# A third value matmul adds the low half in PSUM, and VectorE alone normalises each head

### What is the reference?

```python
q = x @ Wq;  k = context @ Wk;  v = context @ Wv        # 16 heads of 64
sim = jnp.einsum('bhid,bhjd->bhij', q, k) * SCALE
attn = jax.nn.softmax(sim, axis=-1)
out = jnp.einsum('bhij,bhjd->bhid', attn, v)
...
x = x + jnp.tanh(g_xattn[0]) * (out @ Wo + bo)          # attention of _layernorm(x)
x = x + jnp.tanh(g_ffn[0]) * ffn(_layernorm(x))
```

### What does the change do?

Step A on TensorE wrote 129 columns for each query tile: the low product in 64, the high one in 64 and the denominator in one, with two matmuls to each context tile. ScalarE copied the low columns to SBUF, VectorE took the reciprocal of the denominator and added the high columns from PSUM, and GpSimd multiplied the sum by the reciprocal. Now three matmuls to each context tile write 65 columns: the low product is added into the columns of the high one. VectorE takes the reciprocal, waits for it, and multiplies from PSUM into the place that O reads. The steps A of ScalarE and of GpSimd are gone from their lists, and nothing else is moved in any list; the buffer `o_un` and two semaphores are gone.

```diff
 def head_output():
-    return ps[:, A_BANK, 0:ST * (VW - 1)].rearrange("p (s d) -> p s d", s=ST)
+    return ps[:, A_BANK, 0:ST * (DH + 1)].rearrange("p (s d) -> p s d", s=ST)
...
# GpSimd
-                elif kind == "A":
-                    pool.wait_ge(s_afree, i + 1)
-                    if i >= 4:
-                        pool.wait_ge(s_wfull, use["O", i // 2 - 2] + 1)
-                    inv = row_inv[:, i % 2, :].unsqueeze(2).broadcast_to([P, ST, DH])
-                    g.tensor_tensor(o32[:, (i // 2) % 2, :, (i % 2) * DH:(i % 2 + 1) * DH], o_un[:, i % 2], inv,
-                                    ALU.mult).then_inc(s_normo, 1)
# ScalarE
-                elif kind == "A":
-                    act.wait_ge(s_afull, i + 1)
-                    if i >= 2:
-                        act.wait_ge(s_normo, i - 1)
-                    a.activation(o_un[:, i % 2], head_output()[:, :, 0:DH], ACT.Copy).then_inc(s_alow, 1)
# VectorE
                 elif kind == "A":
-                    dve.wait_ge(s_alow, i + 1)
-                    v.reciprocal(row_inv[:, i % 2, :], head_output()[:, :, 2 * DH])
-                    v.tensor_tensor(o_un[:, i % 2], o_un[:, i % 2], head_output()[:, :, DH:2 * DH],
-                                    ALU.add).then_inc(s_afree, 1)
+                    dve.wait_ge(s_afull, i + 1)
+                    own(v.reciprocal(row_inv[:, i % 2, :], head_output()[:, :, DH]))
+                    if i >= 4:
+                        dve.wait_ge(s_wfull, use["O", i // 2 - 2] + 1)
+                    inv = row_inv[:, i % 2, :].unsqueeze(2).broadcast_to([P, ST, DH])
+                    v.tensor_tensor(o32[:, (i // 2) % 2, :, (i % 2) * DH:(i % 2 + 1) * DH],
+                                    head_output()[:, :, 0:DH], inv, ALU.mult).then_inc(s_normo, 1)
# TensorE
                     if i >= 1:
-                        pe.wait_ge(s_afree, i)
+                        pe.wait_ge(s_normo, i)
                     for s in range(ST):
                         rows = slice(TILE_AT[s], TILE_AT[s] + P)
-                        first = s * (VW - 1)
+                        out = head_output()[:, s, :]
                         for c in range(NKT):
                             if s == 0 and c % 2 == 0:
                                 wait_exp_cut(pe, i, c // 2)
-                            mm(ps[:, A_BANK, first:first + VW - 1], e_s[:, i % 2, 0, c, rows], v_all[:, c, i, 0:VW - 1],
-                               start=(c == 0), stop=False)
-                            last = mm(ps[:, A_BANK, first + DH:first + VW - 1], e_s[:, i % 2, 1, c, rows],
-                                      v_all[:, c, i, DH:VW - 1], start=False, stop=(c == NKT - 1))
+                            mm(out, e_s[:, i % 2, 0, c, rows], v_all[:, c, i, DH:VW - 1], start=(c == 0), stop=False)
+                            mm(out[:, 0:DH], e_s[:, i % 2, 0, c, rows], v_all[:, c, i, 0:DH], start=False, stop=False)
+                            last = mm(out, e_s[:, i % 2, 1, c, rows], v_all[:, c, i, DH:VW - 1], start=False,
+                                      stop=(c == NKT - 1))
                     last.then_inc(s_afull, 1)
```

More of the change, by code:

```diff
@@ L130 @@
         norm.0 cut.wv.2 tern.0 cut.wk.0 cut.wk.2 cut.wq.0 cut.wq.2 cut.wq.3 tern.2 tern.3
-        umake.0 E.0.0 E.0.2 E.1.0 E.1.1 E.1.2 A.0 E.2.0 E.2.2 tern.4 A.1 E.3.0 E.3.1 E.3.2 E.4.1 A.2
-        tern.5 E.5.0 E.5.1 E.5.2 E.6.0 A.3 E.6.1 A.4 E.6.2 E.7.0 E.7.1 E.7.2 E.8.0 A.5 E.8.1 E.8.2 residual.0 E.9.1 A.6
-        A.7 E.9.2 tern.7 A.8 E.10.0 A.9 A.10 E.12.0 E.12.2 E.13.0 A.11 E.13.1 E.13.2 E.14.0 E.14.1 A.12 A.13 A.14 A.15
+        umake.0 E.0.0 E.0.2 E.1.0 E.1.1 E.1.2 E.2.0 E.2.2 tern.4 E.3.0 E.3.1 E.3.2 E.4.1
+        tern.5 E.5.0 E.5.1 E.5.2 E.6.0 E.6.1 E.6.2 E.7.0 E.7.1 E.7.2 E.8.0 E.8.1 E.8.2 residual.0 E.9.1
+        E.9.2 tern.7 E.10.0 E.12.0 E.12.2 E.13.0 E.13.1 E.13.2 E.14.0 E.14.1
     """,
@@ L139 @@
         peak.wo.0 V.9 V.11 K.1.0 K.1.1 peak.wo.1 K.2.0 R.0 S.0.0 S.0.1 E.0.0 S.0.2 R.1 E.0.1 E.0.2 K.2.1 S.1.0 S.1.1
[L140 to L147, removed]
+        S.1.2 E.1.0 R.2 E.1.1 K.3.0 sum.4 E.1.2 S.2.0 K.3.1 R.3 S.2.1 E.2.0 E.2.1 S.2.2 E.2.2 S.3.0 E.3.0 R.4
+        S.3.1 E.3.1 S.3.2 E.3.2 K.4.0 S.4.0 E.4.0 S.4.1 E.4.1 S.4.2 R.5 sum.5 E.4.2 K.4.1 S.5.0 S.5.1 R.6 E.5.0
+        S.5.2 E.5.1 E.5.2 O.0 cut.fb.0 S.6.0 S.6.1 E.6.0 K.5.0 R.7 S.6.2 E.6.1 K.5.1 S.7.0 E.6.2 S.7.1 sum.6
+        E.7.0 S.7.2 R.8 O.1 E.7.1 S.8.0 E.7.2 K.6.0 E.8.0 S.8.1 R.9 S.8.2 K.6.1 S.9.0 cut.wo.0 E.8.1 E.8.2 E.9.0
+        S.9.1 R.10 S.9.2 E.9.1 cut.wo.1 sum.7 E.9.2 S.10.0 S.10.1 O.2 S.10.2 R.11 E.10.0 cut.wo.2 K.7.0 R.12
+        E.10.1 S.11.0 E.10.2 K.7.1 S.11.1 E.11.0 E.11.1 S.11.2 S.12.0 E.11.2 E.12.0 R.13 S.12.1 S.12.2 E.12.1
+        E.12.2 S.13.0 S.13.1 O.3 E.13.0 R.14 S.13.2 E.13.1 E.13.2 O.4 cut.wo.3 S.14.0 S.14.1 R.15 E.14.0
+        S.14.2 E.14.1 E.14.2 S.15.0 E.15.0 S.15.1 E.15.1 S.15.2 E.15.2 O.5 O.6 O.7
     """,
@@ L242, in flamingo_core @@
         row_max = sb("row_max", [SUB, 2, ST], BF16)
-        row_inv, o_un = sb("row_inv", [P, 2, ST], F32), sb("o_un", [P, 2, ST, DH], F32)
+        row_inv = sb("row_inv", [P, 2, ST], F32)
         bound, bound_all = sb("bound", [P, 2 + ST], F32), sb("bound_all", [P, 2 + ST], F32)
@@ L371, in flamingo_core @@
         s_elow = [[sem(f"exp_low{n}{b}") for b in range(SBANKS)] for n in range(2)]
-        s_afull, s_alow, s_afree = sem("values_full"), sem("values_low"), sem("values_free")
+        s_afull = sem("values_full")
         s_normo = sem("head_normalised")
```

### What does the profiler show before the change?

The page is one execution under the profiler, slowest core; times in us unless marked ns, Lnnn a source line. Parts: engine busy times, 40 slices in busy tenths (PEclk is TensorE's granted clock), DMA queues, the critical chain, the costliest instruction groups (busy, mean ns, idle before and its releaser), DMA issues.

```text
span 260.1 us, 4756 instructions; the slowest of 8 cores (252.1 to 260.1 us)
## 1 busy us (share of the span) xinstructions
PE 192.0 (74%) x1749; PEld 147.7 (57%) x1749; DVE 185.7 (71%) x382; ACT 151.3 (58%) x328; POOL 114.8 (44%) x121
## 2 busy tenths in 40 slices
PE   0022969780988956996889989695985997796995
PEld 0011945550576634675677658473864675695784
DVE  6594983799686579765968988879696668637522
ACT  0245944980375467694779899977675710156600
POOL 7020942997040454242786545972098300007700
PEclk9999997997699999897999999989599998699999
DMA  4999930140019920910040271001000000000011
GB/s 112 318 300 364 285 68 0 27 150 0 3 30 291 323 91 0 210 28 15 4 163 3 62 161 30 3 0 31 3 1 3 0 3 0 0 3 3 4 35 35
DMA packets 11894, 20.52 MB, mean 79 GB/s; under 512 B 3360, under 2 KB 6144, under 8 KB 11360
## 3 DMA queue, kind: packets, MB, share of 16 engines
q1 hardware_dynamic: 11376, 20.19, 27.1%
q10 hardware_dynamic: 496, 0.04, 0.1%
HBM read 17.77 MB, written 0.46 MB: 70 GB/s over the span
## 4 chain that ended last, share of the span: by engine, by line
DVE 31%; PE 30%; ACT 13%; POOL 9%; DMA 8%; issue 6%; SPq 2%; DVEq 0%; ACTq 0%; POOLq 0%
PE ps L1173 5%; DVE row_max L810 5%; PE ps L994 4%; PE ps L1133 4%; DVE keys_a L800 4%; DMA e_room<-in_wv 4%; POOL e_room L327 4%; PE ps L1024 3%; DMA rows<-in_w_fc 3%; DVE rows L418 3%; ACT e_room L662 2%; SPq L481 2%; PE ps L1011 2%; POOL wk_s L540 2%; ACT tern L639 2%
## 5 line engine op out<-in xcount | busy, mean ns | idle before, releaser
L327 POOL TENSOR_TENSOR e_room<-e_room 125x448 f16<-125x448 f32 x33 | 38.4, 1175 | 28.8 <-ACT e_room L671 28.8
L810 DVE TENSOR_REDUCE row_max<-ps 112x1 bf16<-112x750 f32 x32 | 30.0, 938 | 12.4 <-PE ps L1024 10.4
L662 ACT ACTIVATE e_room<-ps,score_scale 125x448 f32<-125x448 f32 x48 | 30.0, 634 | 14.6 <-PE ps L1051 9.7
L994 PE MATMUL ps<-proj_t,ctx_s 128*125 128x512 f16 x108 | 29.1, 422 | 4.7 <-ACT ctx_s L622 4.6
L1011 PE MATMUL ps<-ctx_s,wk_s 128*128 128x375 f16 x144 | 26.3, 329 | 4.3 <-DVE q_b L793 2.0
L671 ACT ACTIVATE e_room<-e_room 125x448 f16<-125x448 f32 x48 | 26.5, 572 | 0.3
L418 POOL TENSOR_SCALAR rows<-rows,fc_inv 128x512 f32<-128x512 f32 (+1 forms) x15 | 15.8, 1071 | 24.6 <-DVE fc_inv L829 24.6
L1050 PE MATMUL ps<-q_a,keys_a 128*125 128x224 f16 x96 | 23.9, 282 | 3.3 <-ACT e_room L662 2.0
L1065 PE MATMUL ps<-vals,e_room 125*128 125x129 f16 x192 | 21.7, 234 | 3.4 <-POOL e_room L327 2.9
L994 PEld LDWEIGHTS ps<-proj_t,ctx_s 128*125 128x125 f16 x108 | 16.0, 152 | 14.3 <-issue 7.8
L1024 PE MATMUL ps<-keys_a,q_a 128*112 128x375 f16 x64 | 17.6, 360 | 7.8 <-DVE row_max L810 6.2
(11 more groups left out here) (168 smaller groups left out, 480.3 us busy)
## 6 DMA issues: line engine op xcount, KB each, us to landing
rows<-in_w_fc SPq DMA_DIRECT2D x4, 1024.0 KB, 12.0
rows<-in_w_proj SPq DMA_DIRECT2D x4, 1024.0 KB, 8.7
stage_q<-in_wq SPq DMA_DIRECT2D x4, 512.0 KB, 16.4
stage_q<-in_wo SPq DMA_DIRECT2D x1, 2048.0 KB, 13.8
e_room<-in_wv SPq DMA_DIRECT2D x3, 512.0 KB, 10.4
fc_t<-in_wk SPq DMA_DIRECT2D x3, 512.0 KB, 12.6
keys_b<-keys_a SPq DMA_DIRECT2D x16, 93.8 KB, 3.3
vals<-in_ctx_t SPq DMA_DIRECT2D x3, 375.0 KB, 10.3
```

What stands on the lines that cost most here:

```text
L327: return eng.tensor_tensor(e_halves(head, 1)[:, b, :], e32[:, b, :], e_halves(head, 0)[:, b, :], ALU.subtract)
L662: a.activation(e32[:, b, :], ps[0:KT, S_BANK + n % S_RING, 0:2 * NQ], ACT.Exp, scale=score_scale[0:KT, :]).then_inc(s_exp, 1)
L810: v.tensor_reduce(row_max[:, i % 2, t:t + 1], ps[0:SUB, M_BANK:M_BANK + 2, 0:KH], AX.XY, ALU.max).then_inc(s_mfree, 1)
L994: last = mm(bank[0:KT, :], ctx_s[:, xh, d, c * KT:(c + 1) * KT], wv_s[:, wh, d, half * D:(half + 1) * D], start=(k == 0), stop=(k == len(t ...
```

### How long did it take before?

| what | value |
|---|---|
| median of 2 runs | 260.57 us (259.85 to 261.28) |
| profiled execution, its own time | 261.85 us |
| profiled execution, span of its slowest core (7) | 260.1 us |
| spans of the 8 cores | 252.1 to 260.1 us |
| PE (matmul) busy | 192.0 us, 74% |
| PEld (weight load) busy | 147.7 us, 57% |
| DVE (VectorE) busy | 185.7 us, 71% |
| ACT (ScalarE) busy | 151.3 us, 58% |
| POOL (GpSimd) busy | 114.8 us, 44% |
| chain that ended last | DVE 31%, PE 30%, ACT 13%, POOL 9%, DMA 8%, issue 6% |

### What did the forecast say?

No engine was full in the attention stage, so the chain of waits was taken as the bound. Of 5 us at most, some 4 less 1 us of cost left 3 us net: 257.5 us, range 254.0 to 261.0.

### Did it help?

Slower: a run takes 1.1% more time than it did.

The changed kernel took 262.77 us (median of 43 runs, 260.74 to 267.0) and the kernel before, beside it, 262.74 us (42 runs, 257.11 to 271.3). The ratio is 1.0108, 95% interval 1.0079 to 1.0136: about 1% slower. A later comparison gave 1.0159 (1.0103 to 1.0215).

A forecast was written before the change was run, and what follows sets the result against it.

The forecast's parts named there:

- Part of the gain is caught by the next wait: Attention stage: other steps keep their order, so about 4 of 5 us is kept, less 1 us of cost, 3 us net.
- The gain itself: Attention hand-over: removing the ScalarE copy and GpSimd product from the chain saves 5 us as an upper bound.
- the half microsecond expected after the last head: After the last head, before the projection: the shorter hand-over should save about half a microsecond.
- The product that must wait for the reciprocal: VectorE, each head: waiting for the reciprocal costs about 0.1 us, 1.6 us in all, perhaps half on the chain.
- The third matmul: TensorE value matmuls: same columns, 3 to 5 ns per further matmul, about 0.05 us a head, under 1 us in all.
- The rival: Value matmuls: weight loads hold each to 43 ns, adding 8 us, kernel 266 us; slower by over 2% given 0.08.
- The forecast's own rows: Chain rows before the change: GpSimd's product stands three times, 2.15, 0.40 and 1.76 us, counted as 4.3 us to save.

### Why was the prediction wrong?

The forecast was 257.5 us, 1.2% faster, with 254 to 261 us as its range; the kernel came out 1.1% slower, at 262.77 us.

**Main cause of the loss: a collision, shown.** VectorE's short operations on the output scale, which have nothing to do with the change, ran into GpSimd's work. ScalarE used to wait 0.97 us for the second head's value matmuls before it copied them, and only then made the exponentials that GpSimd's next cut (the low half of the exponentials) needs. With the copy gone, GpSimd's cut and the 2 us division of a weight group behind it came 0.8 us sooner against VectorE's list, and a 128 x 1 product on VectorE took 1.91 us instead of 0.16, or the operation `bo_bc` after it 1.88 us instead of 1.14, on every core. The next row maximum stood behind it, so TensorE waited 4.6 us for VectorE there in the slowest core, where it had waited 1.3 us. From the second to the third head's values the kernel took 11.9 us instead of 8.6. With the division held back by one wait, and nothing else altered, this stretch took 8.2 us and the kernel 0.9975 of before (0.9928 to 1.0022), against 1.0108 and 1.0159 without it.

The Trainium skill, "SBUF — State Buffer", section "Who interferes with whom", says that VectorE and GpSimd share a pair of SBUF ports, which the one that issues first holds for its whole instruction while the other is blocked, and that a VectorE instruction with two SBUF inputs contends with a GpSimd instruction that reads SBUF. The trace agrees: the product, with two SBUF inputs, started 0.07 us behind GpSimd's division and ended with it, at 126.87 us.

**"Part of the gain is caught by the next wait", 3 us net: this is the step that failed.** It held that the order of the other steps stays. The order within each list did; the order between engines did not. The removal was priced by what stood on the chain, and work off the chain was taken to be worth nothing either way. It moved GpSimd into VectorE's way, and that cost 1.0 to 1.8%. This table sets the four kernels side by side: the ratio of the slowest core's time to that of the kernel before, and the mean span of the 8 cores (of the kernel before: 255.3 us beside the 0.9975 and the 0.9994, 254.9 us beside the 1.0159 and the 0.9889). The kernels with two matmuls leave the low half of the values out of the output.

| hand-over by VectorE alone, with | collision as it came | GpSimd's division held back |
|---|---|---|
| three matmuls (the change) | 1.0108 and 1.0159; 257.7 and 258.5 us | 0.9975; 254.8 us |
| two matmuls | 0.9994; 256.6 us | 0.9889; 254.8 us |

In both rows the kernel gains when the division is held back, by 1.0 to 1.8% of the slowest core and by 1.8 to 3.7 us of the mean span. Not all of the four were timed on the same chip, but each beside the kernel before on its own.

**The gain itself: not shown at the size that was put down.** Some 5 us were the bound, and 4 us less 1 us of cost the forecast. The new hand-over with two matmuls and without the collision is the nearest to it, at 0.9889 (0.9827 to 0.9950), which would be 2.9 us; but the few runs behind that ratio have medians of 260.0 and 259.6 us, the mean span of the cores fell by 0.1 us, and from the first to the last head the profiled cores gained 0.6 us. So the gain lies between nothing and 3 us. The traces say why it can be small. VectorE was done with a head's result, in the median of all heads and cores, 2.5 us after its last value matmul before the change and 2.8 us after it: two steps were gone from the hand-over, but VectorE comes to its own step no sooner. TensorE had waited for that bank for 0.2 us in all on the slowest core, and for GpSimd's cuts for 2.9 us, which fell to 2.4. Of the half microsecond expected after the last head 0.1 us came (51.6 to 51.5 us).

The product that must wait for the reciprocal was sized nearly right: from the start of the one to the end of the other went from 0.35 to 0.49 us, 0.14 us a head against some 0.1.

**The third matmul: right per matmul, open in the whole.** An estimate of 3 to 5 ns each and 0.05 us a head was given; the trace has 87 to 92 ns for a context tile and 46 ns a head, 0.7 us in all. The rival, that weight loads would hold each to 43 ns, fell: three matmuls in 92 ns are 31 ns each. But in the timed runs with the collision, going from two matmuls to three cost 1.1 to 1.6%, nearly as much as the collision itself; without the collision it cost 0.9% by the ratios, whose intervals overlap, and nothing by the mean span. The three matmuls alone in the kernel before, 1.0059 (0.9944 to 1.0174), don't settle it. So a good part of the loss may need both, the third matmul and the collision: either one taken out brought the kernel back to the time of before. No trace shows how the two would add up, and this stays open.

**The forecast's own rows had a sign.** GpSimd's product of a head stood on the chain with 2.15, 0.40 and 1.76 us, and the middle of its 16 times on that core is 0.40. One instruction at five times its usual length was read as a price to be saved; it was also a hint that GpSimd and VectorE were already holding each other up. During the 2.15 us VectorE ran a rounding of 1.22 us; no run took these cases apart.

**The clock: a part, and a follower.** While TensorE waited those 4.6 us it did next to nothing, and its clock fell. Windows of the changed kernel, slowest core: the stretch and its length, busy PE, PEld, DVE, ACT and POOL with their instructions, the granted clock, the DMA share and GB/s:

```profile
125.00:130.00 5.00, 0.38 (x3) 0.26 (x3) 4.96 (x6) 1.49 (x3) 2.86 (x2) 0.87 0.00 0
130.00:136.00 6.00, 6.00 (x51) 4.47 (x50) 3.75 (x8) 2.82 (x6) 2.37 (x2) 0.54 0.31 98
```

0.54 is close to the lower level, 1.2 of 2.4 GHz. In the two cores of this run whose clock was low when the work went on the stretch took 13.2 us; in the four whose clock fell early in the stall 11.7 to 11.9; in the two whose clock did not fall again 10.6 and 10.8. So the clock can add 1 to 2.5 us to a core's stall. It is not the cause: in the profile of the repeated change the clock was low for 10.7 us between the first and the last head, against 9.8 of before, and the kernel was still 1.6% slower.

**A second collision** took 0.8 us on each core. From head 5 to 6 the kernel takes 11.4 us where GpSimd's cut begins 0.1 us before VectorE's rounding (the cut then takes 1.04 us, the rounding 2.02), and 12.2 us or more where the rounding is first (cut 2.01, rounding 1.24). Before, all 8 cores were of the first kind, after the change all of the second; with ScalarE's two neighbours swapped in the kernel before, six took 11.4 and two 12.2 us. It is still there, on all 8 cores, in the changed kernel with the division held back, which ran at 0.9975. This was read from the traces, and no run took it away alone.

### What carries over to other kernels?

A step that leaves an engine's list moves everything behind it to an earlier time, on that engine and on those that it feeds. Before pricing such a removal, look at what VectorE and GpSimd do in the microseconds that follow: where GpSimd will start a long operation sooner, VectorE's shortest operations can cost its whole length. A tiny operation whose time is many times that of its neighbours, with no idle time before it, and that ends with the other engine's instruction, was that wait here, and one wait on the other engine gave the loss back. A step that is gone from a hand-over brings nothing either where the engine that takes over comes to it no sooner.

### What did the runs show of the hardware?

- A blocked VectorE operation is counted as busy, not as idle: 1.91 us for 128 x 1 numbers, against 0.16 free. `bo_bc` (128 x 512) took 0.47 us free, 1.06 to 1.22 us in most cores of the kernel before, 1.88 us behind the division and 2.05 us at worst.
- The first to start went ahead, and 0.1 us decided: the same cut took 1.04 or 2.01 us and the same rounding 2.02 or 1.24 us.
- Matmuls of 65 and 64 columns with a 128-column weight load each followed one another every 31 ns at the full clock (three in 92 ns).
